# A gated linear-attention block between two FP4 feed-forward layers: square roots moved into the projection rounds, the last two silus put off, one table set named for Ln and Exp, whole turns rounded by ScalarE

**Profile.** How to read it: one execution, slowest core, us unless ns; L and a number is a source line. 1 busy time by engine, 2 the same in 40 slices (tenths; PEclk the granted TensorE clock), 3 DMA queues, 4 the chain that set the end, 5 groups by cost and what they waited for, 6 DMA issues and landing times.

```text
span 250.9 us, 2236 instructions
## 1 busy us (share of the span) xinstructions
PE 133.8 (53%) x601; PEld 97.9 (39%) x601; DVE 185.8 (74%) x386; ACT 101.8 (41%) x188; POOL 105.8 (42%) x134
## 2 busy tenths in 40 slices
PE   0056463666778469999100000331928866678654
PEld 0023132454566458888000000221604445456544
DVE  3867728799879964755629999999657889988630
ACT  2423333543133224465899852020433254433220
POOL 2508503555655553645300125265136444455520
PEclk9999675999979858999755555555865799999775
DMA  7500000000000000000000000000000000000010
GB/s 203 124 0 1 0 0 0 0 0 4 1 0 0 1 3 0 0 0 0 0 0 0 0 0 0 0 5 0 0 0 0 0 3 21 21 21 22 21 44 21
DMA packets 6220, 3.24 MB, mean 13 GB/s; under 512 B 512, under 2 KB 6208, under 8 KB 6208
## 3 DMA queue, kind: packets, MB, share of 16 engines
q1 hardware_dynamic: 5680, 2.74, 4.1%
q10 hardware_dynamic: 528, 0.36, 0.5%
HBM read 2.05 MB, written 1.05 MB: 12 GB/s over the span
## 4 chain that ended last, share of the span: by engine, by line
POOL 28%; DVE 23%; issue 23%; PE 16%; ACT 7%; DMA 1%; POOLq 1%; DVEq 0%
POOL q_val L687 11%; POOL q_fp L694 11%; PE psum L388 9%; POOL norm_scale L678 3%; PE psum L353 3%; DVE q_round L808 2%; DVE stats L799 2%; DVE tangent L1008 2%; DVE q_round L811 2%; ACT psum L509 2%; DMA x_tok<-in_L_attn_x_dram 1%; DVE recip L1033 1%; PE psum L317 1%; DVE psum L998 1%; DVE psum L1011 1%
## 5 line engine op out<-in xcount | busy, mean ns | idle before, releaser
L694 POOL TENSOR_TENSOR q_fp<-q_round,q_nscale 128x960 f32<-128x960 f32 (+3 forms) x21 | 30.1, 1432 | 55.7 <-DVE q_round L811 55.7
L509 ACT ACTIVATE psum<-q_val 128x960 int32<-128x960 f32 (+1 forms) x16 | 13.9, 867 | 58.0 <-POOL q_val L687 58.0
L687 POOL TENSOR_TENSOR q_val<-q_in,q_inv 128x960 f32<-128x960 f32 (+3 forms) x21 | 30.9, 1471 | 11.1 <-DVE q_inv L826 11.1
L353 PE MATMUL psum<-down_T,xh_T 128*128 128x128 f32 (+1 forms) x192 | 29.1, 310 | 9.6 <-ACT xh_T L521 9.6
L353 PEld LDWEIGHTS psum<-down_T,xh_T 128*128 128x128 f32 (+1 forms) x192 | 27.9, 221 | 13.8 <-ACT xh_T L521 11.7
L808 DVE SCALAR_TENSOR_TENSOR q_round<-psum,q_val 128x960 f32<-128x960 int32 (+3 forms) x21 | 19.2, 916 | 15.6 <-ACT psum L509 7.8
L397 PE MATMUL psum<-wo_sb,kv 128*128 128x128 f32 x32 | 7.1, 393 | 43.6 <-DVE kv L1046 43.6
L333 PE MATMUL psum<-gate_T,pre_T 128*128 128x352 f32 x32 | 18.0, 655 | 17.9 <-ACT silu L527 16.0
L805 DVE TENSOR_REDUCE q_amax<-q_in 128x60 f32<-128x960 f32 (+3 forms) x21 | 19.1, 910 | 8.3 <-ACT q_in L491 7.8
L397 PEld LDWEIGHTS psum<-wo_sb,kv 128*128 128x128 f32 x32 | 6.4, 295 | 44.5 <-issue 39.5
L388 PE MATMUL psum<-a_T,proj_w 128*128 128x256 f32 x96 | 22.5, 385 | 0.0
(11 more groups left out here) (106 smaller groups left out, 288.7 us busy)
## 6 DMA issues: line engine op xcount, KB each, us to landing
x_tok<-in_L_attn_x_dram SPq DMA_DIRECT2D x4, 256.0 KB, 4.3
out_dram<-x_tok SPq DMA_DIRECT2D x8, 128.0 KB, 1.8
w_raw<-in_L_ffn_w_down_dram ACTq DMA_DIRECT2D x1, 176.0 KB, 3.7
w_raw<-in_L_ffn_w_gate_dram ACTq DMA_DIRECT2D x1, 128.0 KB, 3.4
w_raw<-in_L_ffn_w_up_dram SPq DMA_DIRECT2D x1, 128.0 KB, 3.5
proj_raw<-in_L_attn_wa_dram SPq DMA_DIRECT2D x1, 128.0 KB, 3.2
proj_raw<-in_L_attn_wq_dram SPq DMA_DIRECT2D x1, 64.0 KB, 4.2
proj_raw<-in_L_attn_wk_dram SPq DMA_DIRECT2D x1, 64.0 KB, 4.0
```

Source lines behind the costliest of these rows:

```text
L353: mm = nc.tensor.matmul(psum[:, DN, t * D:(t + 1) * D], xh_T[0:n, s % 2, t, c, :], down_T[0:n, c, :], start=(c == 0), stop=(c == NCH - 1))
L509: nc.scalar.activation(sq_ps[:, lo:hi], q_val[:, q_slot(f, s), lo:hi], ACT.Square, scale=FOURTH_SCALE).then_inc(q_squared, 1)
L687: nc.gpsimd.tensor_tensor(blocks(q_val[:, slot, lo:hi]), blocks(q_in[:, slot, lo:hi]), spread(q_inv[:, slot, lo // BLOCK:hi // BLOCK], n), ...
L694: nc.gpsimd.tensor_tensor(blocks(q_fp4[:, slot, lo:hi]), blocks(q_round[:, slot, lo:hi]), spread(q_nscale[:, slot, lo // BLOCK:hi // BLOCK ...
```

**Old kernel.**

| quantity | before |
|---|---|
| time, median of 3 (lowest, highest) | 252.39 us (252.16, 252.75) |
| time of the profiled execution | 252.65 us |
| span of the profiled execution, first to last instruction | 250.9 us |
| granted TensorE clock, mean over the span | 0.786 |
| busy VectorE (DVE) | 185.8 us, 74% |
| busy TensorE (PE) | 133.8 us, 53% |
| busy GpSimd (POOL) | 105.8 us, 42% |
| busy ScalarE (ACT) | 101.8 us, 41% |

**Task.**

```python
inv_norm = rsqrt(sum(square(x), -1) + EPS);  xn = inv_norm * x * gamma * dim ** 0.5
q, k, v, a, g = xn @ wq, xn @ wk, xn @ wv, xn @ wa, xn @ wg
a_real, a_imag = split(a, 2, axis=-1);  a_complex = complex(a_real, a_imag)
magnitude = sigmoid(abs(a_complex));  phase = angle(a_complex)
a_complex = complex(magnitude * cos(phase), magnitude * sin(phase))
# linear recurrence over the tokens: y[t] = a[t] * y[t-1] + (k * v)[t]
_, y = associative_scan(binary_operator, (a_complex, k * v), axis=1)
y = q * real(y);  y = y * silu(g);  return y @ wo
```

**Patch.** Sqrt is taken in the projection rounds, chunk by chunk, into SBUF in place; the gate of the last two pairs is only copied there, and its silu and the product with q come later. Denominators 0 and 1 stand ahead of VectorE's last `from_psum`. Ln and Exp run chunk by chunk with one table set named by hand. The whole turns are taken by a ScalarE copy that writes an integer, and VectorE subtracts it with one scalar_tensor_tensor. VectorE's steps of the phase are put in another order among the chunks.

```diff
@@ -205,6 +205,7 @@
         real_ready = sem("real_ready")
         qk_copied = sem("qk_copied")
         gate_ready = sem("gate_ready")
+        late_gate_ready = sem("late_gate_ready")
         kv_ready = sem("kv_ready")
         side_ready = sem("side_ready")
         radius2_ready = sem("radius2_ready")
@@ -532,6 +533,7 @@
                 nc.scalar.copy(a_T[:, i % 2, :], psum[:, A_XT, 0:PD]).then_inc(a_T_ready, 1)
 
             def take(i):
+
                 slot = i % 2
                 act.wait_ge(projected, i + 1)
                 wait(act, kv_ready, i - 1)
@@ -540,7 +542,15 @@
                 nc.scalar.copy(qk[:, slot, :, :].rearrange("p h n -> p (h n)"), psum[:, A_QK[slot], :]).then_inc(qk_copied, 1)
                 nc.scalar.activation(a_sq[:, slot, :, :].rearrange("p h n -> p (h n)"), psum[:, A_RI[slot], :],
                                      ACT.Square).then_inc(a_squared, 1)
-                nc.scalar.activation(gate[:, slot, :], psum[:, A_VG[slot], N:2 * N], ACT.Silu).then_inc(gate_ready, 1)
+                if i < PAIRS - 2:
+                    nc.scalar.activation(gate[:, slot, :], psum[:, A_VG[slot], N:2 * N], ACT.Silu).then_inc(gate_ready, 1)
+                else:
+                    nc.scalar.copy(gate[:, slot, :], psum[:, A_VG[slot], N:2 * N]).then_inc(gate_ready, 1)
+
+            def magnitude(c):
+                at = slice(c * CHUNK, (c + 1) * CHUNK)
+                act.wait_ge(radius2_ready, 2 * c + 2)
+                nc.scalar.activation(radius[:, at], radius[:, at], ACT.Sqrt).then_inc(radius_ready, 1)
 
             def norm_later(f, s):
 
@@ -599,39 +609,45 @@
 
             take(0)
             copy_a(1)
-            for i in range(1, PAIRS):
-                if i + 1 < PAIRS:
-                    copy_a(i + 1)
+            for i in range(1, PAIRS - 2):
+                copy_a(i + 1)
                 take(i)
-
+            copy_a(PAIRS - 1)
+            nc.scalar.activation(warm[:, :], half_pi[:, :], ACT.Sqrt)
+            take(PAIRS - 2)
+            for c in range(CHUNKS - 1):
+                magnitude(c)
+            take(PAIRS - 1)
+            magnitude(CHUNKS - 1)
+
+            nc.scalar.preload_act_table_set("natural_log_exp_and_others")
+            act.wait_ge(consts, 4)
             act.wait_ge(kv_ready, PAIRS)
             act.wait_ge(ffn_added, PAIRS)
             for c in range(CHUNKS):
-                act.wait_ge(radius2_ready, 2 * c + 2)
-                nc.scalar.activation(psum[:, HIGH[c], :], radius[:, c * CHUNK:(c + 1) * CHUNK], ACT.Sqrt
-                                     ).then_inc(radius_ready, 1)
-            act.wait_ge(consts, 4)
+                at = slice(c * CHUNK, (c + 1) * CHUNK)
+                low = psum[:, LOW[c], :]
+                act.wait_ge(denom_ready, c + 1)
+                nc.scalar.activation(low, denom[:, at], ACT.Ln, bias=tiny[:, 0:1]).then_inc(log_ready, 1)
+                act.wait_ge(log_ready, c + 1)
+                nc.scalar.activation(low, low, ACT.Exp, scale=-1.0).then_inc(recip_ready, 1)
 
             for c in range(CHUNKS):
                 at = slice(c * CHUNK, (c + 1) * CHUNK)
-                act.wait_ge(denom_ready, c + 1)
-                nc.scalar.activation(psum[:, LOW[c], :], denom[:, at], ACT.Ln, bias=tiny[:, 0:1]).then_inc(log_ready, 1)
-            for c in range(CHUNKS):
-                act.wait_ge(log_ready, c + 1)
-                nc.scalar.activation(psum[:, LOW[c], :], psum[:, LOW[c], :], ACT.Exp, scale=-1.0).then_inc(recip_ready, 1)
-
-            for c in range(CHUNKS):
-                at = slice(c * CHUNK, (c + 1) * CHUNK)
-                low, high = psum[:, LOW[c], :], psum[:, HIGH[c], :]
+                low = psum[:, LOW[c], :]
                 act.wait_ge(tangent_ready, c + 1)
                 nc.scalar.activation(low, tangent[:, at], ACT.Arctan, scale=-2.0).then_inc(atan_ready, 1)
-                act.wait_ge(denom_ready, c + 1)
-                nc.scalar.activation(high, high, ACT.Tanh, scale=0.5).then_inc(tanh_ready, 1)
+                act.wait_ge(radius_ready, c + 1)
+                nc.scalar.activation(psum[:, HIGH[c], :], radius[:, at], ACT.Tanh, scale=0.5).then_inc(tanh_ready, 1)
                 act.wait_ge(atan_ready, c + 1)
                 nc.scalar.activation(low, low, ACT.Copy, scale=float(1.0 / np.pi)).then_inc(turn_ready, 1)
 
-            nc.scalar.activation(warm[:, :], half_pi[:, :], ACT.Silu)
-            for c in range(CHUNKS):
+            def whole(c):
+
+                act.wait_ge(angle_ready, c + 1)
+                nc.scalar.copy(psum[:, LOW[c], :].bitcast(I32), tangent[:, c * CHUNK:(c + 1) * CHUNK]).then_inc(whole_ready, 1)
+
+            def waves(c):
                 at = slice(c * CHUNK, (c + 1) * CHUNK)
                 act.wait_ge(frac_ready, c + 1)
                 nc.scalar.activation(cosine[:, at], turns[:, at], ACT.Abs).then_inc(abs_ready, 1)
@@ -639,6 +655,18 @@
                 act.wait_ge(abs_ready, c + 1)
                 nc.scalar.activation(psum[:, LOW[c], :], cosine[:, at], ACT.Sin, scale=float(-2 * np.pi),
                                      bias=half_pi[:, 0:1]).then_inc(cos_ready, 1)
+
+            whole(0)
+            whole(1)
+            nc.scalar.activation(warm[:, :], half_pi[:, :], ACT.Silu)
+            waves(0)
+            whole(2)
+            waves(1)
+            whole(3)
+            waves(2)
+            for i in range(PAIRS - 2, PAIRS):
+                nc.scalar.activation(gate[:, i % 2, :], gate[:, i % 2, :], ACT.Silu).then_inc(late_gate_ready, 1)
+            waves(3)
 
             norm_x(1, 0, 0, 0)
             norm_x(1, 1, 0, PD)
@@ -745,15 +773,20 @@
             for d in range(PAIRS + 4):
                 ffn_step(0, d)
 
-            for i in range(PAIRS):
+            def gated(i):
                 at, slot = slice(i * N, (i + 1) * N), i % 2
-                pool.wait_ge(a_squared, i + 1)
-                nc.gpsimd.tensor_tensor(radius[:, at], a_sq[:, slot, 0, :], a_sq[:, slot, 1, :], ALU.add
-                                        ).then_inc(radius2_ready, 1)
                 pool.wait_ge(qk_copied, i + 1)
                 pool.wait_ge(gate_ready, i + 1)
+                wait(pool, late_gate_ready, i + 3 - PAIRS)
                 nc.gpsimd.tensor_tensor(q_gate[:, at], qk[:, slot, 0, :], gate[:, slot, :], ALU.mult
                                         ).then_inc(q_gate_ready, 1)
+
+            for i in range(PAIRS):
+                pool.wait_ge(a_squared, i + 1)
+                nc.gpsimd.tensor_tensor(radius[:, i * N:(i + 1) * N], a_sq[:, i % 2, 0, :], a_sq[:, i % 2, 1, :], ALU.add
+                                        ).then_inc(radius2_ready, 1)
+                if i < PAIRS - 2:
+                    gated(i)
 
             def sine_kv(c):
                 at = slice(c * CHUNK, (c + 1) * CHUNK)
@@ -772,6 +805,8 @@
             sine_kv(2)
             sine_back(1)
             sine_kv(3)
+            gated(PAIRS - 2)
+            gated(PAIRS - 1)
             layer_norm_scale(1, 0)
             sine_back(2)
             sine_back(3)
@@ -979,15 +1014,20 @@
             norm_a(6)
             from_psum(0)
             norm_a(7)
-            for i in range(1, PAIRS):
+            def denominator(c):
+                at = slice(c * CHUNK, (c + 1) * CHUNK)
+                dve.wait_ge(real_ready, 2 * c + 2)
+                dve.wait_ge(radius_ready, c + 1)
+                nc.vector.scalar_tensor_tensor(out=denom[:, at], in0=real_abs[:, at], scalar=2.0, in1=radius[:, at],
+                                               op0=ALU.mult, op1=ALU.add).then_inc(denom_ready, 1)
+
+            for i in range(1, PAIRS - 1):
                 from_psum(i)
-
-            dve.wait_ge(real_ready, PAIRS)
-            for c in range(CHUNKS):
-                at = slice(c * CHUNK, (c + 1) * CHUNK)
-                dve.wait_ge(radius_ready, c + 1)
-                nc.vector.scalar_tensor_tensor(out=denom[:, at], in0=real_abs[:, at], scalar=2.0, in1=psum[:, HIGH[c], :],
-                                               op0=ALU.mult, op1=ALU.add).then_inc(denom_ready, 1)
+            denominator(0)
+            denominator(1)
+            from_psum(PAIRS - 1)
+            denominator(2)
+            denominator(3)
 
             for c in range(CHUNKS):
                 at = slice(c * CHUNK, (c + 1) * CHUNK)
@@ -1000,23 +1040,39 @@
                 nc.vector.scalar_tensor_tensor(out=tangent[:, at], in0=denom[:, at], scalar=2.0, in1=low,
                                                op0=ALU.subtract, op1=ALU.mult).then_inc(tangent_ready, 1)
 
-            dve.wait_ge(consts, 4)
-            for c in range(CHUNKS):
-                at = slice(c * CHUNK, (c + 1) * CHUNK)
-                low, high = psum[:, LOW[c], :], psum[:, HIGH[c], :]
+            def angle(c):
                 dve.wait_ge(turn_ready, c + 1)
-                nc.vector.tensor_tensor_scan(tangent[:, at], low, zeros[:, :], 0.0, ALU.add, ALU.add
```

(36 more changed lines are left out.)

**Outcome.** The edit saved 3.2% of the run time.

The changed kernel takes 244.77 us (median of 4 runs, 243.79 to 245.16), against 252.57 us for the kernel before (252.16 to 253.79). The ratio is 0.9678, 95% interval 0.9633 to 0.9722.

What follows compares the result with a forecast made beforehand. The path follows ScalarE, then a solid VectorE up to and behind the cosine product. That product comes 6.7 us earlier, less 0.3 us lost behind it: 252.4 - 6.4 = 246.0 us, range 244.5 to 248.2 us.

Steps and rivals of the forecast that it cites:

- The first reciprocal: VectorE's start after one Ln and one Exp: near 125.6 instead of 130.78 us, so 5.2 us earlier.
- The Sqrt load: On ScalarE, moves behind the copy at 115.74 us, where ScalarE would otherwise wait for projections.
- The last pair: Take 7 on ScalarE, after the roots of three chunks: about 0.4 us late, last root done near 123.0 us.
- The integer copy: ScalarE's copy of chunk 0 follows its last turn near 136.8 us, so the first fraction waits about 0.4 us.
- The cosine product: The first one on VectorE starts near 144.5 instead of 151.21 us, 6.7 us earlier, integer-copy wait included.
- the end of the tangent steps: VectorE's twelve tangent steps (8.2 us) end near 133.9 us instead of 139.0.
- The last deduction: Behind the cosine product, where VectorE bounds the stretch, nearly all the gain is passed on, less 0.3 us.
- The rest of the span: Outside the changed stretch: no movement of its own forecast; 252.4 - 6.4 = 246.0 us, range from 244.5.
- The strongest way to a slower kernel: Alternating Ln and Exp reload tables: six loads more, 7.7 us, cosine product near 154.4, time near 255.6 us; slower 0.05.

**Why the prediction was right in its mechanism and too small in its size.**

**The main cause.** The kernel is faster because VectorE's solid stretch before the cosine products begins 5.24 us sooner and has four roundings of 0.58 us fewer, against a new wait of 0.36 us and about 0.25 us that the new order of its steps costs. Between ScalarE's first copy of q and k and the first cosine product the profiles show 53.16 us before and 46.17 us after, 6.99 us less, and 46.18 us in a second profile. Undoing one part at a time lengthened this stretch by 2.89 us (Ln and Exp in two passes and two sets), 2.15 us (roots, their load and the last silus back in their places) and 1.99 us (rounding on VectorE). The first two put VectorE's start 3.26 and 2.14 us later, 5.40 us together against the 5.24, so they hardly overlap. The order of VectorE's steps was not undone by itself; with the rounding on VectorE in both, first scan to cosine product took 12.22 us in the old order and 12.47 in the new.

**The first reciprocal, said to come 5.2 us earlier: right.** VectorE's first tangent step went from 130.78 to 124.63 us, 6.15 us, and 0.91 of that was there before the change acts; 5.24 remain. The Sqrt load found its place behind the last input copy. The last pair was said to be taken about 0.4 us late and was 0.16 us late (22.28 us behind the first copy instead of 22.12).

**The integer copy, said to make the first fraction wait about 0.4 us: right.** The fraction waited 0.36 us for ScalarE. With the rounding on VectorE the wait was gone, but each of four chunks took 0.58 us again, the stretch was 1.99 us longer, and the kernel took 246.71 us instead of 244.77.

**The cosine product, said to come 6.7 us earlier: 0.3 us short.** It came 7.90 us earlier as read, 6.99 without the 0.91. Of the 0.3 us, 0.16 were gained by the end of the tangent steps and 0.12 behind them.

**The last deduction, 0.3 us lost behind the cosine product: this step failed.** Nothing was lost there: 99.69 us before, 99.59 us after, with the last twelve matmuls at the slow clock in both, although GpSimd had 1.38 us more to do in the next 23.8 us. VectorE, busy 23.39 of these, passed the whole gain on. These two terms make the predicted 6.4 us out of 6.99.

**The rest of the span, taken as unchanged, with a range that ended at 244.5 us: this step failed too, and it is the larger part.** The measured ratio stands for 8.1 us (252.57 x 0.0322), or 244.3 us from a time before of 252.39. In the profiles 0.91 us of the difference lies ahead of the first copy, where the instructions are the same. It was not the change's: the unaltered changed kernel, run again, had that copy at 97.86 instead of 97.14 us. About half of the 0.91 us lies in four matmuls that took 2.26 us instead of 2.71 near 31 us, at a mean granted TensorE clock of 0.69 instead of 0.62 (28 to 36 us), though the first matmul of both kernels had started alike (14.38 and 14.36 us). The prediction had no term for how far the stretches move that the change leaves alone: 97.14 to 98.61 us up to the first copy and 98.16 to 99.94 us behind the cosine product, over eight profiles. Of the movement behind the cosine product 1.33 us are the clock at the last twelve matmuls (1.60 or 2.93 us). Ahead of the first copy the clock is not all: the first matmul itself started up to 0.83 us apart (13.76 to 14.59 us), and why stays open. So the range was too narrow on the side of a larger gain, and chance decided on which side of its end the time fell: run again, the same kernel was 2.5% faster (ratio 0.9753, interval 0.9716 to 0.9790) instead of 3.2%, 6.2 us instead of 8.1. That this comes close to the predicted 6.4 us is chance as well, as the changed stretch is worth 6.99.

**The strongest way to a slower kernel, eight table loads and 255.6 us: a real way, not taken.** The line that names the set prevents it. Without it the trace has the eight loads, and the kernel took 254.21 us, 0.85% slower than the one before (interval 0.54 to 1.16%). For this way the prediction put the cosine product at 154.4 us, 9.9 us behind its main forecast of 144.5, though eight loads instead of one are only 9.0 us more by its own 1.28 us a load. Measured were 9.51 us more than in the changed kernel, as in series a switch cost 1.34 us. The Trainium skill, "ScalarE: Activation LUTs", section "Table sets: the hidden batching unit", says that one set holds both Ln and Exp and that Ln followed by Exp then needs one load. The trace agrees: one load of 1.28 us at 121.99, then all eight calls. The Trainium skill, "ScalarE: Activation LUTs", section "What ACT_TABLE_LOAD costs", gives 1283 ns for the load and about 2.66 us for a switch with its drain; the load's own time agrees with the trace, the total does not, as 1.34 us were measured per switch, and the measurement decides.

**What stays open.** The parts are told apart by the stretch, less well by the time. With roots, load and silus back where they were, the kernel took 246.61 us beside 245.93 for the changed one, 0.68 us more, while the stretch was 2.16 us longer. The profiled run of it met the fast clock at its end, which can account for 1.1 us of that in this pair of profiles; whether it does so regularly was not tried. With the rounding back on VectorE the ratio was 0.9785 (0.9755 to 0.9815), clear of the changed kernel's first 0.9678 but not of its second, 0.9753.

**What to carry to other kernels.**

Look for the place where one engine turns solid, and bring its first input forward chunk by chunk: running Ln and Exp alternately over chunks in one set was worth 2.9 us here, with the load of 1.28 us that it saves, but alternating without the common set costs 1.34 us a switch and was slower than the old order. Load a table where its engine waits for another anyway, and put work with a late consumer (here two silus of the gate) behind it. A gain of a few microseconds is judged best between two events that enclose the change; elsewhere the same work moved by up to 1.8 us.

**What the runs showed of the hardware.**

- The granted TensorE clock at the very end decides 1.3 us of this kernel: its last twelve matmuls took 2.93 us at a granted clock of 0.50 in the changed kernel and 1.60 us at 1.00 in the one with the rounding on VectorE. PE ran the same sequence ahead of them in both, and the twelve matmuls before took 2.93 us in both. But the twelve before those took 2.24 us in the changed kernel and 1.60 in the other, so the clock fell at different places in the same sequence; and then it rose in the other during the six matmuls (1.24 instead of 1.49 us) ahead of the last twelve, and stayed low in the changed kernel. The kernel's text does not decide it: the same kernel, the one with the roots back behind the last pair, ended with 2.93 us in one profile and 1.60 in another. The Trainium skill, "TensorE: Matmul & The Clock Gate", section "What's actually happening", says that one kernel meets different numbers of slow matmuls from run to run; these two profiles of one kernel agree.
- A ScalarE copy from float32 in SBUF to integer in PSUM took no longer than other copies of its size: two took 1.11 us together, and single ones 0.57 us for 128x512. VectorE's scalar_tensor_tensor with the integer operand took 0.69 us, and the float subtract before had taken 0.68.
